# A gap of 32 bytes between two blocks of attention weights, so that a placing transfer has 32 runs of 2048 bytes in place of 16 of 4096

## The chip, the cores and the metric

The kernel runs on one core of a Trainium2 chip. The metric is the device time of one execution in microseconds (us). Five engines run their own instruction streams and meet at semaphores: PE (TensorE, matrix products), DVE (VectorE), ACT (ScalarE), POOL (GpSimd, here the issuer of gathers) and SP (SyncE, here the issuer of plain transfers). Sixteen DMA engines move what SP and POOL issue.

## The reference

One layer of attention on the edges of a graph (6250 nodes, 200,000 edges sorted by `dst`), with a residual and a layer norm. In the function, `src = edges[:, 0]` is the tensor that the kernel sorts by, and each edge attends among its own eight heads:

```python
Q = (x @ Wq.T + bq).reshape(-1, 8, 32)          # K and V alike
scores = jnp.einsum('ehd,egd->ehg', Q[src], K[tgt]) * scale
attn = softmax(scores, axis=-1)                 # over g: 8 x 8 weights for each edge
msg = jnp.einsum('ehg,egd->ehd', attn, V[tgt]).reshape(-1, 256)
msg = msg + edge_emb[edge_types]
messages = segment_sum(msg @ Wo.T + bo, src, num_segments=6250)
out = layernorm(x + messages)
```

## The kernel before, in words

The kernel has four stages. The first counts edges by node. The second sorts them by source node and writes K and V of every node to a table in HBM (`kv_tab`). The third, the loop, does the attention, and the fourth adds the residual and the norm.

Sorted edges are padded so that every eight slots (a block) belong to one node. A super tile has 128 blocks of eight slots; there are 239 (`NS`). On chip a partition holds one slot of each of 8 groups (`TPS`), so 128 partitions are 16 blocks (`BLK`) of eight partitions. The engines work on several super tiles at a time, one step of each per turn of the loop; the loop is unrolled ten times (`UNROLL`) and in each engine the order of the steps is written out by hand in its `body`.

For super tile s the steps are:

- POOL gathers 8 x 128 rows of K and V into one of five buffers of `kv` (L819), and waits for `valued` of the super tile that used the buffer before.
- DVE transposes K (`kt`, L1016), PE makes scores (`ps`, L905), DVE transposes them (`sx`, L1060) and takes off the maximum (L1075), ACT takes the exponentials (`ex`, L862), DVE sums them (`den`, L1054) and inverts.
- DVE writes the weights `at` (L1084): two blocks of 512 elements a partition, one for each value of `odd`. The two are the same weights under two masks (`rm` carries the mask `own`): a block of eight partitions keeps its weights in the one and has zeros in the other. Block `odd` is meant for even or odd blocks of partitions. `at` is a single buffer: before the write DVE waits for `spread`, that is, until the placing of the super tile before has landed.
- SP places them (`spread_out`, L777): it waits for `weighed` (L771), then issues eight transfers of 16 partitions each, from `at` to the block diagonal of `ad`. Transfer n takes partitions 16 n to 16 n + 15 and writes blocks 2 n and 2 n + 1 of `ad`; the masks make everything off the diagonal zero. `ad` has two buffers. Each transfer is 64 KB.
- PE multiplies `ad` with V (`values`, L921; 128 matrix instructions in the trace) when all eight transfers have landed (`spread` at 128), into `po`. Its end, `valued`, releases DVE's transpose `mt` (L1027), SP's next use of that half of `ad`, and POOL's next gather into that buffer.
- PE sums blocks by node (L954) and projects (L964), ACT copies, and SP stores the rows (`sums`, `firsts`, L764 and L765). SP also loads the Q rows of a window (`q_win`, L754) and, every fifth super tile, the indices (`slot_idx`, L745).

Order in SP's `body` for the turn of s: Q window of s + 3, store of s - 5, placing of s - 1, then, in every fifth turn, the indices. In DVE's: `mt` of s - 3, `den` of s - 1, scores of s, `at` of s - 1, `kt` of s + 1. In PE's: scores of s, sums of s - 3, Q of s + 2, projection of s - 4, values of s - 2.

Of the kernel before, what the change touches and what calls it, by code (L numbers as in the profile page):

```python
# [21 lines left out]
FP32 = mybir.dt.float32  # L22
# [7 lines left out]
P = 128  # L30
# [4 lines left out]
H = 8  # L35
# [12 lines left out]
TPS = SLOTS  # L48
# [4 lines left out]
RING = 5  # L53
# [21 lines left out]
def build(nc, x, src, dst, kind, wq, bq, wk, bk, wv, bv, emb, wo, bo, out):  # L75
    with ExitStack() as ctx:
        def sb(name, shape, dt=FP32, c=ctx):
            return c.enter_context(nc.sbuf_tensor(name, shape, dt))

        def sem(name):  # L80
            return ctx.enter_context(nc.semaphore(name))
# [52 lines left out]
        with ExitStack() as c1:  # L134
# [21 lines left out]
            @block.sync  # L156
            def _(sp):
                for n, a in enumerate((src, kind, dst)):
                    sp.dma_start(field[0:EP, n, :], a.rearrange("(p e) -> p e", p=EP)).then_inc(fields_in, 16)
                    if n == 0:  # L160
                        sp.wait_ge(fields_in, 16)
                for i, w in enumerate((wq, wk, wv)):
                    sp.dma_start(wl[:, 2 * i:2 * i + 2, :], w.rearrange("(c p) f -> p c f", p=P)).then_inc(weights_in, 16)
                sp.dma_start(wol[:, :], wo).then_inc(weights_in, 16)
                for i, b in enumerate((bq, bk, bv)):
                    sp.dma_start(bias[:, i * HD:(i + 1) * HD], b.unsqueeze(0).to_broadcast([P, HD])).then_inc(bias_in, 16)
                sp.dma_start(bo_row[:, :], bo.unsqueeze(0)).then_inc(bias_in, 16)
# [511 lines left out]
        with ExitStack() as c3:  # L679
# [8 lines left out]
            ex = sb("ex", [P, 2, TPS, H, H], FP32, c3)  # L688
            den = sb("den", [P, TPS, H], FP32, c3)
            rm = sb("rm", [P, 2, TPS, H], FP32, c3)  # L690
            at = sb("at", [P, 2, TPS, H, H], FP32, c3)
            ad = sb("ad", [P, 2, BLK, TPS * H * H], FP32, c3)
            mt = sb("mt", [P, 2, HD + KINDS], FP32, c3)
            member = sb("member", [P, 2, P], FP32, c3)
# [14 lines left out]
            spread = [sem(f"spread{r}") for r in range(RING)]  # L709
# [12 lines left out]
            def has(s):  # L722

                return not isinstance(s, int) or 0 <= s < NS

            def late(s, first):

                return not isinstance(s, int) or s >= first

            def uses(i, k, ring, n):  # L730

                return n * (UNROLL // ring * i + k // ring + 1)

            def before(i, k, lag):

                return i + (k - lag) // UNROLL, (k - lag) % UNROLL

            @block.sync
            def _(sp):
                def load(m, c):  # L740

                    if isinstance(m, int) and m * HALF_RING >= NS:
                        return
                    to = slice(c * HALF_RING, (c + 1) * HALF_RING)
                    sp.dma_start(slot_idx[:, to, :], slot_dst[bass.ds(m * (HALF_RING * SUP), HALF_RING * SUP)]  # L745
                                 .rearrange("(s p j) -> p s j", p=P, j=TPS)).then_inc(idx_in[c], 16)

                def load_q(s, k):

                    if late(s, 2):  # L750
                        sp.wait_ge(q_made, s - 1)
                        sp.sem_inc(pass_sp, 1)
                    at = sp.value_load(window_at[0:1, bass.ds(s, 1)], min_val=0, max_val=NT * P)
                    sp.dma_start(q_win[:, k % 2, :], q_rows[bass.ds(at, P), :]).then_inc(q_in[k % 2], 16)  # L754

                def store(s, k):

                    sp.wait_ge(rows_ready, s + 1)
                    sp.sem_inc(pass_sp, 1)
                    if late(s, 1):  # L760
                        sp.wait_ge(sums_out, 32 * s)
                        sp.sem_inc(pass_sp, 1)
                    at = sp.value_load(window_at[0:1, bass.ds(s, 1)], min_val=0, max_val=NT * P)
                    sp.dma_start(sums[bass.ds(at + 1, P), :], rows[:, k % 2, :]).then_inc(sums_out, 16)  # L764
                    sp.dma_start(firsts[bass.ds(s, 1), :].rearrange("s (a b) -> s a b", a=8),  # L765
                                 rows[P - 1:P, k % 2, :].rearrange("p (a b) -> p a b", a=8)).then_inc(sums_out, 16)

                def spread_out(s, k):

                    sp.wait_ge(weighed, s + 1)  # L770
                    sp.sem_inc(pass_sp, 1)  # L771
                    if late(s, 2):
                        sp.wait_ge(valued, 2 * s - 2)
                        sp.sem_inc(pass_sp, 1)
                    for n in range(BLK // 2):
                        r = slice(2 * SLOTS * n, 2 * SLOTS * (n + 1))
                        sp.dma_start(ad[r, k % 2, 2 * n:2 * n + 2, :],  # L777
                                     at[r, :, :, :, :].rearrange("p b j g h -> p b (j g h)")).then_inc(spread[k % RING], 16)

                def body(i, k):  # L780
                    s = UNROLL * i + k
                    if has(s + 3):
                        load_q(s + 3, (k + 3) % UNROLL)
                    if has(s - 5):
                        store(s - 5, (k - 5) % UNROLL)
                    if has(s - 1):
                        spread_out(s - 1, (k - 1) % UNROLL)
                    if k % HALF_RING == HALF_RING - 1 and has(s):
                        sp.wait_ge(k_turned, 2 * s + 2)
                        sp.sem_inc(pass_sp, 1)  # L790
                        load(2 * i + k // HALF_RING + 2, k // HALF_RING)

                load(0, 0)
                load(1, 1)
                sp.wait_ge(ad_clear, 2)
                for s in range(-3, 0):
                    body(-1, s + UNROLL)
                for k in range(UNROLL):
                    body(0, k)
                with sp.Fori(*LOOPS) as i:  # L800
                    for k in range(UNROLL):
                        body(i, k)
                for s in range(LOOPS[1] * UNROLL, NS + 5):
                    body(s // UNROLL, s % UNROLL)
                sp.wait_ge(sums_out, 32 * NS)
# [190 lines left out]
            def _(dve):  # L996
# [22 lines left out]
                def body(i, k):  # L1019
                    s = UNROLL * i + k  # L1020
                    now, old, new = has(s), has(s - 1), has(s + 1)
                    par, was = k % 2, (k - 1) % 2
# [55 lines left out]
                    if old:  # L1078
                        dve.wait_ge(DCH, masked)
                        if late(s, 2):  # L1080
                            a, c = before(i, k, 2)
                            dve.wait_ge(spread[c % RING], uses(a, c, RING, 128))
                        for odd in range(2):
                            last = dve.tensor_tensor(at[:, odd, :, :, :], ex[:, was, :, :, :],  # L1084
                                                     rm[:, odd, :, :].unsqueeze(2).to_broadcast([P, TPS, H, H]), ALU.mult)
                        last.then_inc(weighed, 1)
                    if new:
# [6 lines left out]

                dve.memset(zero_c[:, :], 0.0).then_inc(zero_c_set, 1)
                body(-1, UNROLL - 2)
                body(-1, UNROLL - 1)
                for k in range(UNROLL):
                    body(0, k)
# [131 lines left out]
```

## Time and profile before

| what | us |
| --- | --- |
| median of three runs | 3620.43 |
| lowest and highest of them | 3606.22, 3623.99 |
| the profiled execution | 3631.41 |
| span in its profile, first to last instruction | 3629.4 |
| share of the span with PE, DVE, ACT, POOL busy | 68%, 76%, 51%, 58% |
| loop, from the first placing transfer to the last value product | 709.6 to 3520.2 |

The profile is one execution with every instruction of the compute engines, every issue of a transfer and every packet of the DMA engines. A group is named by its line, engine and operation, with `out<-in` for the tiles; SPq is an issue or a wait of SP's queue. A wait is put down to what released it. An issue's duration is the time that the issuing queue spent on it, and not that of the data.

### The profile page before, as it was taken

What the parts mean: (1) busy time and instruction counts of PE and PEld (TensorE: products, weight loads), DVE (VectorE), ACT (ScalarE), POOL (GpSimd) and SP (SyncE); (2) the same over time, 40 slices, a digit from 0 to 9 for tenths busy, and PEclk for the clock granted to TensorE, in tenths of its full rate; (3) what the DMA queues carried; (4) which work ended last, traced back from release to release, by engine and by line L of the source; (5) the groups of instructions that cost most, each with busy time, mean ns of one, the idle gap of its engine ahead of it and who ended that gap; (6) DMA issues with size and microseconds to landing.
All of it is one profiled execution on the core that took longest, in us unless ns stands there. A gap on an engine that the chain in (4) does not pass through costs nothing. (4 is left out here: it accounts for less than half of the span.)

```text
span 3629.4 us, 136681 instructions
## 1 busy us (share of the span) xinstructions
PE 2469.1 (68%) x51693; PEld 2082.5 (57%) x51693; DVE 2742.7 (76%) x4277; ACT 1861.8 (51%) x5630; POOL 2112.7 (58%) x2028
## 2 busy tenths in 40 slices
PE   7957301377777777777777777777777776777860
PEld 7933201266666666666666666666666665666650
DVE  8999998677777777776777777777777767778854
ACT  0012300466565666665666665666656655667740
POOL 0013200477666766676767666776676666767736
PEclk9999755589888988888889888998898888989985
DMA  1053100488878877887778777888788878874443
GB/s 37 0 177 115 68 0 0 123 243 232 219 220 222 232 218 215 225 232 209 223 216 236 219 215 211 235 225 224 217 229 223 219 216 228 222 197 73 76 76 85
DMA packets 362255, 639.69 MB, mean 176 GB/s; under 512 B 123939, under 2 KB 219090, under 8 KB 361436
## 3 DMA queue, kind: packets, MB, share of 16 engines
q0 software_dynamic: 157264, 419.68, 41.9%
q1 hardware_dynamic: 190940, 200.51, 20.6%
q8 instruction: 450, 7.37, 0.9%
q10 hardware_dynamic: 13360, 10.16, 0.8%
q14 instruction: 241, 1.97, 0.2%
HBM read 546.59 MB, written 49.59 MB: 164 GB/s over the span
## 5 line engine op out<-in xcount | busy, mean ns | idle before, releaser
L819 POOL DMA_INDIRECT kv<-kv_tab,slot_idx x1912 | 1977.4, 1034 | 1094.0 <-issue 553.6
L921 PE MATMUL po<-ad,kv 128*32 128x128 f32 x30592 | 1116.1, 314 | 480.8 <-DMA ad<-at 464.5
L921 PEld LDWEIGHTS po<-ad,kv 128*32 128x32 f32 x30592 | 1049.7, 129 | 527.3 <-issue 520.8
L862 ACT ACTIVATE ex<-sx 32x128 f32<-32x128 f32 x3824 | 1176.3, 308 | 255.4 <-DVE sx L1075 211.9
L840 ACT ACTIVATE qd<-qt 32x256 f32<-32x256 f32 x956 | 395.9, 414 | 535.7 <-DVE qt L1009 352.1
L1016 DVE STREAM_TRANSPOSE kt<-kv 128x1024 f32<-128x1024 f32 x478 | 565.3, 1218 | 13.2 <-DMA kv<-kv_tab,slot_idx 13.2
L905 PE MATMUL ps<-kt,qd 128*32 128x64 f32 x15296 | 384.0, 228 | 203.2 <-issue 137.7
L905 PEld LDWEIGHTS ps<-kt,qd 128*32 128x32 f32 x15296 | 310.3, 113 | 269.5 <-issue 256.3
L1084 DVE TENSOR_TENSOR at<-ex,rm 128x512 f32<-128x512 f32 x478 | 308.9, 686 | 186.4 <-DMA ad<-at 185.7
L1027 DVE STREAM_TRANSPOSE mt<-po 128x256 f32<-128x256 f32 x239 | 105.7, 442 | 387.2 <-PE po L921 370.3
L1054 DVE TENSOR_REDUCE den<-ex 128x64 f32<-128x512 f32 x239 | 253.7, 1062 | 25.1 <-issue 12.8
L1060 DVE STREAM_TRANSPOSE sx<-ps 128x512 f32<-128x512 f32 x239 | 167.5, 701 | 135.0 <-PE ps L905 130.2
L1067 DVE TENSOR_REDUCE mx<-sx 128x64 f32<-128x512 f32 x239 | 220.1, 921 | 0.0
L562 DVE TENSOR_TENSOR keys<-keys 128x1024 f32<-128x1024 f32 x161 | 197.4, 1226 | 5.5
L563 DVE TENSOR_TENSOR keys<-keys 128x1024 f32<-128x1024 f32 x161 | 196.1, 1218 | 0.0
L954 PE MATMUL pb<-member,mt 128*128 128x128 f32 x956 | 176.5, 309 | 25.6 <-issue 8.1
L935 PE MATMUL pq<-q_win,taker 128*128 128x256 f32 x478 | 180.4, 461 | 19.6 <-DMA q_win<-q_rows 19.4
L196 PE MATMUL hist<-oh_hi,oh_lo 125*128 125x49 bf16 x1600 | 163.2, 278 | 21.0 <-DVE oh_lo L245 20.5
L196 PEld LDWEIGHTS hist<-oh_hi,oh_lo 125*128 125x128 bf16 x1600 | 156.6, 150 | 27.5 <-DVE oh_lo L245 27.0
L847 ACT ACTIVATE nodes_t<-pb 128x256 f32<-128x256 f32 x239 | 91.6, 383 | 154.9 <-PE pb L955 149.9
L954 PEld LDWEIGHTS pb<-member,mt 128*128 128x128 f32 x956 | 133.7, 202 | 58.9 <-issue 55.6
L964 PE MATMUL py<-wot,nodes_t 128*128 128x128 f32 x956 | 166.1, 298 | 0.5 <-ACT rows L854 0.5
(181 smaller groups left out, 2270.2 us busy)
## 6 DMA issues: line engine op xcount, KB each, us to landing
ad<-at SPq DMA_DIRECT2D x1912, 64.0 KB
kv<-kv_tab,slot_idx POOLq DMA_INDIRECT x1912
q_win<-q_rows SPq DMA_DIRECT2D x239, 128.0 KB
sums<-rows SPq DMA_DIRECT2D x239, 64.0 KB
kv_tab<-qkv SPq DMA_DIRECT2D x49, 256.0 KB, 2.0
q_rows<-zero ACTq DMA_DIRECT2D x1, 6528.0 KB, 28.2
firsts<-rows SPq DMA_DIRECT2D x239, 0.5 KB
sums<-zero ACTq DMA_DIRECT2D x1, 3264.0 KB, 11.4
```

The lines of the kernel that those rows point to most:

```text
L196: last = pe.matmul(hist[:, 0:NT], oh_lo[0:EP, par, :, k], oh_hi[0:EP, par, :, k], start=False, stop=False, skip_group_check=True)
L562: tick(dve.tensor_tensor(to_lo, lo, hi, ALU.min))
L819: gp.indirect_dma_start(out=kv[:, r, j, :], out_offset=None, in_=kv_tab, in_offset=bass.IndirectOffsetOnAxis(ap=slot_idx[:, k, j:j + 1].bi ...
L840: last = act.activation(qd[r, k % 2, :, H * q:H * q + H], qt[r, :, :], ACT.Copy)
L862: last = act.activation(ex[32 * q:32 * q + 32, k % 2, :, :, :].rearrange("p (f i) g h -> p i f g h", i=BT)[:, x], sx[32 * x:32 * x + 32, k ...
L905: last = pe.matmul(ps[32 * i:32 * i + 32, k % 2, half, :, SLOTS * b:SLOTS * b + SLOTS], qd[:, k % 2, BPT * (BT * half + i) + b, :], kt[:, ...
L921: last = pe.matmul(po[32 * x:32 * x + 32, k % 2, P * half:P * half + P], kv[:, k % RING, j, HD + g * DH:HD + (g + 1) * DH], ad[:, k % 2, : ...
L954: pe.matmul(pb[:, c * P:(c + 1) * P], mt[:, k % 2, c * P:(c + 1) * P], member[:, k % 2, :], start=True, stop=True)
L1016: dve.transpose(kt[:, half, :, :, :].rearrange("p i g r -> p i (g r)"), kv[:, k % RING, BT * half:BT * half + BT, 0:HD]).then_inc(k_turned, 1)
L1054: summed_up = tick(dve.tensor_reduce(den[:, :, :], ex[:, was, :, :, :].rearrange("p j g h -> p j h g"), AX.X, ALU.add))
L1067: most = tick(dve.tensor_reduce(mx[:, :, :], sx[:, par, :, :].rearrange("p (f g) c -> p f c g", f=2), AX.X, ALU.max))
L1084: last = dve.tensor_tensor(at[:, odd, :, :, :], ex[:, was, :, :, :], rm[:, odd, :, :].unsqueeze(2).to_broadcast([P, TPS, H, H]), ALU.mult)
```

## The change

The buffer `at` gets eight more elements (32 bytes) behind each block of 512: a partition's row goes from 1024 elements to two rows of 520. DVE writes the first 512 of each row, through a view that has the old shape, and the transfers read the first 512 of each. In `at` the two blocks of a partition no longer touch; in `ad`, where they are written to, they still do. The number of transfers, their bytes, their partitions and the waits around them stay.

```diff
-            at = sb("at", [P, 2, TPS, H, H], FP32, c3)
+            at = sb("at", [P, 2, TPS * H * H + H], FP32, c3)
...
                         sp.dma_start(ad[r, k % 2, 2 * n:2 * n + 2, :],
-                                     at[r, :, :, :, :].rearrange("p b j g h -> p b (j g h)")).then_inc(spread[k % RING], 16)
+                                     at[r, :, 0:TPS * H * H]).then_inc(spread[k % RING], 16)
...
                         for odd in range(2):
-                            last = dve.tensor_tensor(at[:, odd, :, :, :], ex[:, was, :, :, :],
+                            last = dve.tensor_tensor(at[:, odd, 0:TPS * H * H].rearrange("p (j g h) -> p j g h", j=TPS, g=H), ex[:, was, :, :, :],
                                                      rm[:, odd, :, :].unsqueeze(2).to_broadcast([P, TPS, H, H]), ALU.mult)
```

## Rows read from the trace of the kernel before

**Rows 1.** The page: span, section 1 (busy us, share, instructions).

```profile
span 3629.4 us, 136681 instructions
...
PE 2469.1 (68%) x51693; PEld 2082.5 (57%) x51693; DVE 2742.7 (76%) x4277; ACT 1861.8 (51%) x5630; POOL 2112.7 (58%) x2028
```

**Rows 2.** Tile ad: duration ns min/median/max, first and last start us.

```profile
L921 PE MATMUL po<-ad,kv x30592: 269/273/423, 718.5 to 3520.2; 128*32 128x128 f32 x200
L777 SPq DMA_DIRECT2D ad<-at x1912: 515/589/2313, 709.6 to 3512.9; - x192
```

**Rows 3.** Waits of all engines: us in total, times, longest us.

```profile
PE po L921 <- DMA ad<-at: 464.5, 194, 5.4
DVE mt L1027 <- PE po L921: 370.3, 189, 8.9
...
DVE at L1084 <- DMA ad<-at: 185.7, 133, 4.0
```

**Rows 4.** Waits of SP's queue.

```profile
SPq L771 <- DVE at L1084: 393.5, 211, 10.1
```

**Rows 5.** Timeline from 2006.2 us: start us, us, engine, line, [idle <-releaser].

```profile
2009.01 1.29 DVE L1084 TENSOR_TENSOR at<-ex,rm 128x512 f32<-128x512 f32 x2
...
2010.55 5.86 SPq L777 DMA_DIRECT2D ad<-at  x8
...
2019.52 1.36 DVE L1084 TENSOR_TENSOR at<-ex,rm 128x512 f32<-128x512 f32 x2
...
2019.72 5.35 PE L921 MATMUL po<-ad,kv 128*32 128x128 f32 x128 [2.07 <-DMA ad<-at]
...
2025.67 0.45 DVE L1027 STREAM_TRANSPOSE mt<-po 128x256 f32<-128x256 f32 x1 [2.51 <-PE po L921]
...
2030.62 0.69 DVE L1084 TENSOR_TENSOR at<-ex,rm 128x512 f32<-128x512 f32 x1
```

**Rows 6.** Tiles rows, slot_idx, out_dram: issues by SP (columns of rows 2).

```profile
L764 SPq DMA_DIRECT2D sums<-rows x239: 342/348/594, 752.1 to 3527.5; - x120
...
L745 SPq DMA_DIRECT2D slot_idx<-slot_dst x48: 395/422/904, 672.8 to 3411.3; - x48
...
L1141 SPq DMA_DIRECT2D out_dram<-xs x5: 372/373/388, 3576.3 to 3625.2; - x5
L1142 SPq DMA_DIRECT2D out_dram<-xs x1: 368/368/368, 3625.6 to 3625.6; - x1
```

**Rows 7.** DMA from 229.6 to 230.5 us; by queue: packets, MB, share of engines.

```profile
DMA packets 144, 0.26 MB, mean 291 GB/s; under 512 B 16, under 2 KB 16, under 8 KB 144
...
q1 hardware_dynamic: 144, 0.26, 75.3%
```

**Rows 8.** DMA from 656.5 to 660 us.

```profile
DMA packets 144, 1.05 MB, mean 300 GB/s; under 512 B 16, under 2 KB 16, under 8 KB 16
...
q1 hardware_dynamic: 144, 1.05, 72.3%
```

**Rows 9.** DMA from 709.6 to 3520.2 us.

```profile
q0 software_dynamic: 151017, 404.21, 52.3%
q1 hardware_dynamic: 159658, 172.73, 23.5%
```

**Rows 10.** Busy time by window.

```profile
core 0: us, PE busy (x) PEld busy (x) DVE busy (x) ACT busy (x) POOL busy (x), PEclk, DMA share, GB/s
709.60:3520.20 2810.60, 2109.59 (x49310) 1807.07 (x49314) 2067.04 (x3654) 1748.52 (x5461) 1951.46 (x1887) 0.87 0.77 209
...
2010.50:2019.70 9.20, 6.95 (x205) 6.03 (x196) 7.33 (x14) 7.51 (x25) 5.12 (x6) 1.00 0.67 161
```

**Rows 11.** Groups of instructions, 709.6 to 3520.2 us: busy us, mean ns, idle before.

```profile
L819 POOL DMA_INDIRECT kv<-kv_tab,slot_idx x1887 | 1952.4, 1035 | 829.9 <-issue 546.3 <-PE po L921 283.3 <-remote 0.3
...
L1084 DVE TENSOR_TENSOR at<-ex,rm 128x512 f32<-128x512 f32 x476 | 307.6, 686 | 186.4 <-DMA ad<-at 185.7
```
## Prediction

> **What bounds the kernel now.** I read the page first: in a span of 3629.4 us no engine is busy throughout (DVE 76%, PE 68%, POOL 58%) [rows 1]. So it is bound by a chain between engines, or by the engines in turn, and not by one of them. The stretch that the change touches is long. The tile view of ad gives its first placing transfer at 709.6 us and its last value matmul at 3520.2 [rows 2]: 2810.6 us for 239 super tiles, 11.76 us each, 77% of the span. Before it lie counting and sorting, behind it the norm; neither holds a placing transfer.
>
> Which wait ends last inside a super tile? The waits, longest first, say that the values (PE po) stood 464.5 us behind the placing transfer, 194 times; the transpose of their result (DVE mt) 370.3 us behind those values; and DVE's at, which overwrites the single buffer of weights, 185.7 us behind the transfer, 133 times [rows 3]. SP waits 393.5 us, 211 times, for at [rows 4]. The reader is to see a ring in these four rows: at is written, SP issues eight transfers, they land, at may be written again. One turn can be followed in the timeline [rows 5]: at from 2009.01 to 2010.30, eight issues from 2010.55 to 2016.41, the values released by the landing at 2019.72, the next at at 2019.52. That turn took 10.51 us and the next one, to 2030.62, 11.10, against a mean of 11.76. Nearly all of it is placing: 5.86 us of issue and some 3.2 us from the last issue to the landing. A second ring runs landing, values (5.35 us from 2019.72), mt at 2025.67, DVE's work up to at in 2030.62; it holds the same placing.
>
> So a placing that lands later by d makes the loop longer, though not by 239 d: at stands behind it in 133 of 239 super tiles (0.56) and the values in 194 (0.81) [rows 3]. I take the mean of the two, 0.68, as the share of d that is felt; its ends are 0.56 and 1.
>
> **The change, part by part.** *DVE.* at still writes two blocks of 512 contiguous elements per partition; only the second starts 32 bytes later. Its row, 686 ns on average [rows 11], stays; I price it at nothing. No row shows another cost or gain of a start that is 32 bytes off; if there is one of a tenth, 0.07 us for each of the two instructions, it lies in the first ring. The buffers behind at move by 64 bytes; nothing is priced for that either.
>
> *SP's issue.* The number of issues stays at eight a super tile. One takes 589 ns in the median (515 the shortest) [rows 2]. Now its source has two runs in each of 16 partitions. What a second run costs an issue is not in the trace for this form; other transfers bound it [rows 6]. The stores of the output have up to 13 runs a partition and take 373 ns, the one with one run 368: 5 ns more. The indices, with five runs of 32 bytes a partition, take 422 against 348 for the sums with one: 74 ns more. Nearest in size of run and in a fixed address is the output, so I take 10 ns, 0.08 us for eight; the upper end is 0.6 us. Below: all other issues here take 0.35 to 0.42 us, and nothing in the profile says why 16 runs of 4096 take 589. If it were the form of 16 single runs that is slow, the new form could be faster by 589 - 348 = 241 ns, 1.9 us for eight. No row gives a reason for that, so it is a rival and no term.
>
> *The runs themselves.* Two quiet stretches price a run. From 229.6 to 230.5 us a store of 128 runs of 2048 bytes goes out: 75.3% of 16 engines for 0.9 us is 10.84 us of engine time, over 128 runs 84.7 ns each, with the 16 small end marks counted in [rows 7]. From 656.5 to 660 it is 128 runs of 8192: 72.3% of 16 for 3.5 us, 316 ns each [rows 8]. The line between gives 162 ns for 4096 (an estimate from these two), so two runs of 2048 cost 169: 8 ns more. An engine has eight placing runs a super tile; if only the last counts it is 0.008 us, if all add up 0.06; I take 0.03.
>
> *The turn between queues.* The gathers of kv go over the same engines on another queue: in the loop they hold 52.3% of the engines, SP's queue 23.5% [rows 9]. 404.21 MB are 98,684 runs of 4096 bytes; 0.523 x 16 x 2810.6 us over these is 238 ns of engine time for 4 KB of gather. A placing transfer was one run per engine; now it is two, and between them an engine may serve a gather run. That costs nothing if the two go out together, 0.24 us if the last transfer's second run alone waits, and 8 x 0.24 = 1.9 us if every transfer waits and all waits add up. The last is far off: in the placing stretch 2010.5 to 2019.7 the engines are busy for 0.67 of the time [rows 10], so an engine that fell behind catches up between two issues. A gather is on the engine 0.52 of the time: 0.52 x 0.24 = 0.12 us is my value. Against that stands a rule of the Trainium skill, "DMA: Bandwidth & Descriptors", section "Queues, rings and completion order": an engine changes queues only between packets, and a packet holds several descriptors. By it the two runs could leave together and this term would be nothing; no row read here shows the order on one engine.
>
> *Sum.* 0.08 + 0.03 + 0.12 = 0.23 us later in a super tile; 0.23 x 0.68 x 239 = 37 us. The profiled execution took 3631.4 us (2.0 around its span) and would take 3669; it lies 0.3% above the median of the runs, 3620.4, which gives 3658. I say 3660. The slower ends together, 0.6 + 0.06 + 0.24 = 0.9 us at 0.68, give 146 us, 3767.
>
> **The rivals.**
>
> *No change that can be told.* Under 0.5%, 18 us, a measurement of this kernel can't tell from no change. If the two runs go out together and the issue stays as long, 0.03 us is left, 5 us: 3625. For it: the price of runs is nearly the same, the bytes are the same, and the output's rows show hardly any cost of more runs. Nor need the transfer change on its writing side, where the two blocks still lie side by side; should it not be split at all, it ends here too.
>
> *Faster by SP.* Place: the eight issues of L777. If an issue falls towards the 348 ns of the sums, up to 1.9 us of a turn go. The gathers then stop it: POOL needs 1035 ns for one and sits 546.3 us in issue over 1887 of them, 0.29 us each [rows 11], so eight take 10.6 us, and no more than 11.76 - 10.6 = 1.16 us can be had: 277 us, 3343. It decides as soon as an issue falls by more than the 0.15 us of the other two terms over eight, 19 ns. Against it: runs in larger number never went with a shorter issue in [rows 6].
>
> *Faster on the engines.* Smaller runs hold an engine for 85 and not 162 ns, so that other work fits between, and the end of a placing transfer may pass one gather run earlier: 0.24 x 0.68 x 239 = 39 us, 3581. Against it: the bytes of a transfer are the same, and its last run ends last. "Perfetto Trace Analysis" of the Trainium skill, section "DMA Optimizations", says that splitting may let work end sooner where engines are generally idle; here they are 0.77 busy in the loop [rows 10], so the trace doesn't meet its condition. [...]
>
> *Much slower.* Every transfer loses a turn and the waits add up: 2.0 us, 325 us at 0.68, 3945. Against it is the idle third of the engines.
>
> **How the numbers follow.** A little slower, 0.40; no change, 0.30; faster on the engines, 0.17; faster by SP, 0.08; much slower, 0.05. Faster by over 0.5% is then 0.25, within it 0.30, slower 0.45. The time is that of the first, 3660, whose own range is 3640 to 3767. The range takes in the first three, 0.87: from a little under 3581 to 3767, so 3565 to 3770.
>
> **What would show it.** In the profile after, the bytes of SP's queue stay, its packets rise by 16 x 1912 = 30,592 and their share of the engines by under a point: the split is made. The median of L777 tells the issue term: 589 to 610 ns is mine, under 570 SP's rival. The time from the last issue to the values tells the turn: some 3.2 us before, 3.3 to 3.4 by my sum. PE's wait for ad, 464.5 us, and DVE's, 185.7, should grow by some tens of microseconds in all, at's own 686 ns not at all. I am wrong if packets don't rise, if L777 moves by more than 20 ns either way, or if at or the gathers change their own durations.

## The result, and the profile after

The changed kernel took 3650.69 us in the median of four runs (3638.18 to 3654.47), the kernel before 3622.21 beside it (3606.22 to 3631.17). The ratio is 1.0078, with a 95% interval of 1.0049 to 1.0108: slower by 28 us. The forecast was 3660, slower by some 40.

First the page of the kernel after: the span, the busy times and SP's queue (packets, MB, share of the 16 engines), and below them SP's queue on the page before.

```profile
span 3636.4 us, 136681 instructions
...
PE 2483.1 (68%) x51693; PEld 2094.6 (58%) x51693; DVE 2742.2 (75%) x4277; ACT 1863.3 (51%) x5630; POOL 2109.1 (58%) x2028
...
q1 hardware_dynamic: 221532, 200.51, 20.7%
```

```profile
q1 hardware_dynamic: 190940, 200.51, 20.6%
```

The busy times are those of before to a percent, at's own instructions take 686 ns and the gathers 1033 (686 and 1035 in [rows 11]). What the change was to do is there to the packet: SP's queue has 221,532 packets and not 190,940, which is 30,592 or 16 x 1912 more, with the same 200.51 MB. So the profile lists each of the two runs as a packet of its own. Then the tile view of ad (duration min/median/max in ns) and the waits (us in total, times, longest) of the kernel after:

```profile
L921 PE MATMUL po<-ad,kv x30592: 269/273/423, 718.1 to 3526.6; 128*32 128x128 f32 x200
L777 SPq DMA_DIRECT2D ad<-at x1912: 585/595/2363, 709.0 to 3520.5; - x192
```

```profile
PE po L921 <- DMA ad<-at: 472.2, 194, 5.5
...
DVE at L1084 <- DMA ad<-at: 188.3, 137, 3.6
```

Against [rows 2] the median of an issue has gone from 589 to 595 ns and the shortest from 515 to 585. The shortest tells more than the median, which hides one issue in eight: before, the issues well under 589 were nearly all the first of their group of eight, and after there are none. Taken by its place over all 239 groups, the first issue has a median of 538 ns before and 634 after, the seven others 587 to 591 before and 589 to 595 after; the eight medians add up to 4.66 us before and 4.79 after, 0.12 us more. (Numbers by place, and the medians over groups below, are worked out from all 239 groups of a trace; no single view prints them.) The whole row, from the start of the first issue to the end of the eighth, is longer than that sum, since single issues take up to 2.3 us: 5.75 us in the median before, 5.81 after. One group after, in the timeline (start us, us, engine, line), and its first issue alone:

```profile
2005.30 1.29 DVE L1084 TENSOR_TENSOR at<-ex,rm 128x512 f32<-128x512 f32 x2
...
2006.85 6.11 SPq L777 DMA_DIRECT2D ad<-at  x8
...
2016.97 1.29 DVE L1084 TENSOR_TENSOR at<-ex,rm 128x512 f32<-128x512 f32 x2 [1.05 <-DMA ad<-at]
...
2017.17 2.15 PE L921 MATMUL po<-ad,kv 128*32 128x128 f32 x36 [2.54 <-DMA ad<-at]
...
2018.52 0.67 SPq L777 DMA_DIRECT2D ad<-at  x1
```

This is the ring of [rows 5]. In these two turns both parts are longer after: the row of issues (6.11 us against 5.86) and the time from the end of the last issue to the values (4.21 against 3.31). Single turns scatter, so the comparison needs all of them. Over the groups whose values waited more than 0.1 us (199 before, 196 after), the median time from the first issue to the values went from 9.92 to 10.01 us, and that from the end of the last issue to the values stayed, 4.17 and 4.16. Each of these medians is good to some 0.1 us (by drawing the groups anew, that of before lies between 4.08 and 4.25 with 95%). The waits for ad [rows 3] grew by 7.7 us for PE and 2.6 for DVE, in a profile whose span is but 7.0 us above that of before: the profiled execution was the fastest of its four, and that of before (3631.41) was slower than all four beside it, so this pair shows little of the 28 us.

### The profile page after: what moved, and what is told of

It reads as the page before. It is cut to its first block and busy times, and to the rows that moved or that the text cites. A ratio compares the mean times of both kernels' runs of the same rounds, so it can differ in the third digit from the quotient of the medians.

```text
span 3636.4 us, 136681 instructions
## 1 busy us (share of the span) xinstructions
PE 2483.1 (68%) x51693; PEld 2094.6 (58%) x51693; DVE 2742.2 (75%) x4277; ACT 1863.3 (51%) x5630; POOL 2109.1 (58%) x2028
## 3 DMA queue, kind: packets, MB, share of 16 engines
q1 hardware_dynamic: 221532, 200.51, 20.7%
## 5 line engine op out<-in xcount | busy, mean ns | idle before, releaser
L921 PEld LDWEIGHTS po<-ad,kv 128*32 128x32 f32 x30592 | 1060.7, 130 | 529.9 <-issue 522.3
```

Source lines behind the costliest of these rows:

```text
L921: last = pe.matmul(po[32 * x:32 * x + 32, k % 2, P * half:P * half + P], kv[:, k % RING, j, HD + g * DH:HD + (g + 1) * DH], ad[:, k % 2, : ...
```

## The experiments

Three theories were put against each other: SP's issue is longer and the ring hands that on; an engine serves a gather run between two runs of a placing transfer (the turn); or the buffers simply lie elsewhere (the layout). All ratios are to the kernel before on the same chip.

**The change again.** No edit.

> The changed kernel once more, against the kernel before on one chip, for a tighter ratio. Three theories of the 28 us. Issue: SP needs longer for a placing transfer with two runs a partition (shortest L777 515 ns before, 585 after; median 589 and 595), some 0.08 us in eight, and the ring hands it on whole. Turn: between two runs an engine serves a gather run. Layout: the buffers behind at lie 64 bytes further on, or the second run starts 32 bytes off. All three expect 1.008 here (1.005 to 1.011).

Measured: 1.0098 (1.0074 to 1.0122), medians 3672.98 and 3634.15. The loss is there again, 36 us by the ratio. The shortest issue is again 585 ns:

```profile
L777 SPq DMA_DIRECT2D ad<-at x1912: 585/596/2646, 709.8 to 3562.0; - x192
```

**The layout alone.**

```diff
             at = sb("at", [P, 2, TPS, H, H], FP32, c3)
+            gap_only = sb("gap_only", [P, 2 * H], FP32, c3)
```

> The kernel before with an unused buffer of 64 bytes a partition behind at: the blocks touch, a transfer has 16 runs of 4096, and all later buffers lie where the change puts them. Issue and turn: 1.000 (0.997 to 1.003), shortest L777 515. Layout: 1.008.

Measured: 1.0018 (0.9999 to 1.0038); the first issue has a median of 538 ns as before. The shift of 64 bytes is not the loss; that it costs nothing at all, the interval does not quite say.

**A delay on SP, and nothing else.**

```diff
                         sp.wait_ge(valued, 2 * s - 2)
                         sp.sem_inc(pass_sp, 1)
+                    for _ in range(2):
+                        sp.sem_inc(pass_sp, 1)
```

> The kernel before with two more semaphore increments on SP ahead of the eight issues, some 0.06 us each by their spacing in the trace, 0.12 us a super tile, 29 us over 239; the transfers are untouched. Issue: the ring hands a delay of SP on, so 1.005 to 1.008. Turn: engines that are behind set the landing, and SP's delay is lost in it: 1.000 to 1.002. Layout: 1.000 to 1.002.

Measured: 1.0065 (1.0043 to 1.0088), 24 us. From the end of at to the first issue the median went from 0.243 to 0.368 us, a delay of 0.125. With the transfers untouched, the same time on SP costs nearly what the change costs.

**Sixteen runs a partition.**

```diff
-            at = sb("at", [P, 2, TPS, H, H], FP32, c3)
+            at = sb("at", [P, 2 * TPS, H * H + H], FP32, c3)
...
-                        sp.dma_start(ad[r, k % 2, 2 * n:2 * n + 2, :],
-                                     at[r, :, :, :, :].rearrange("p b j g h -> p b (j g h)")).then_inc(spread[k % RING], 16)
+                        sp.dma_start(ad[r, k % 2, 2 * n:2 * n + 2, :].rearrange("p b (j x) -> p (b j) x", x=H * H),
+                                     at[r, :, 0:H * H]).then_inc(spread[k % RING], 16)
...
-                            last = dve.tensor_tensor(at[:, odd, :, :, :], ex[:, was, :, :, :],
+                            last = dve.tensor_tensor(at[:, odd * TPS:(odd + 1) * TPS, 0:H * H].rearrange("p j (g h) -> p j g h", g=H), ex[:, was, :, :, :],
```

> A gap of 32 bytes behind every 64 elements: a transfer is 256 runs of 256 bytes, 16 a partition, the bytes and the eight issues as before. Turn: up to 15 gather runs between the runs of a transfer in place of one, so at least five times the loss, 1.04 or more. Issue: what SP needs goes with the form (two dimensions) and not with the number of runs, so 1.008 as for the change, and a little more for the engines' own cost, some 7 ns a run by the two quiet stretches, 0.1 us a transfer on an engine: 1.008 to 1.02.

Measured: 1.0535 (1.0503 to 1.0566), 194 us, where the turn theory had 1.04 or more and the issue theory at most 1.02. Here the turn theory was right and the issue theory missed. The tile view, the waits, and SP's queue from 709.6 to 3520.2 us say where it is:

```profile
L777 SPq DMA_DIRECT2D ad<-at x1912: 587/617/2582, 709.4 to 3725.3; - x192
```

```profile
PE po L921 <- DMA ad<-at: 614.4, 201, 6.3
...
DVE at L1084 <- DMA ad<-at: 326.9, 159, 4.8
```

```profile
q1 hardware_dynamic: 568190, 158.64, 28.4%
```

The issue is longer in all eight places now (median 617 ns; the medians by place add up to 4.93 us, 0.27 more than before). The other part is new: from the last issue to the values 4.80 us pass (205 groups) and not 4.17, 0.63 more. 0.27 + 0.63 = 0.90 us in each of 239 super tiles is 215 us, near the 194. SP's queue holds 28.4% of the engines and not 23.5% in the same window [rows 9]. In the loop a placing packet takes 244 ns in the mean with 4096 bytes, 124 with 2048 and 22.6 with 256; so the packets of one engine's share of a transfer take 244 ns whole, 248 in two runs and 361 in sixteen. Eight times the 117 ns more is 0.94 us, enough for the 0.63 without any turn; that turns add nothing is not shown. With two runs the same sum is 8 x 4 ns = 0.03 us, too little to be seen in the medians here.

**Only the first transfer split.**

```diff
+                        to = slice(0, 3, 2) if n == 0 else slice(2 * n, 2 * n + 2)
-                        sp.dma_start(ad[r, k % 2, 2 * n:2 * n + 2, :],
+                        sp.dma_start(ad[r, k % 2, to, :],
```

> The buffers of the kernel before, no gap; only the first of the eight transfers is split, on its writing side: its two blocks go to blocks 0 and 2 of ad in place of 0 and 1 (so the weights of that block reach the wrong sums; the work is the same). Issue: in the change the first issue of a group rose most (shortest L777 515 to 585, the others' median 589 to 595), so nearly the whole loss is back: 1.005 to 1.008, as the delay of 0.12 us gave. Turn: an eighth of the loss, 1.001.

Measured: 1.0068 (1.0047 to 1.0090), 25 us. One split transfer of eight costs most of what eight do (1.0078 and 1.0098); by the turn theory it would have been an eighth. Its issue alone, in the timeline, beside the tile view:

```profile
2001.52 0.67 SPq L778 DMA_DIRECT2D ad<-at  x1
```

```profile
L778 SPq DMA_DIRECT2D ad<-at x1912: 521/591/2330, 709.7 to 3552.5; - x192
```

Over all groups the first issue has a median of 672 ns, the others 583 to 591 as before; the sum is 4.79 us.

**All but the first split.**

```diff
+                        to = slice(2 * n - 1, 2 * n + 2, 2) if n > 0 else slice(2 * n, 2 * n + 2)
-                        sp.dma_start(ad[r, k % 2, 2 * n:2 * n + 2, :],
+                        sp.dma_start(ad[r, k % 2, to, :],
```

> The opposite: the first transfer whole, the seven others split in the same way (to blocks 2n-1 and 2n+1). Issue: seven times some 5 ns, 0.035 us in a super tile: 1.001 to 1.003, and a shortest L777 of 515 again. Turn: seven eighths of the loss, and the last transfer is among them: 1.007 to 1.010.

Measured: 1.0063 (1.0045 to 1.0081), 23 us. The issue theory expected 1.001 to 1.003 and missed: the first transfer, whole again, did not get its 515 back.

```profile
L778 SPq DMA_DIRECT2D ad<-at x1912: 578/595/2102, 709.3 to 3542.0; - x192
```

By place the first has a median of 594 ns, the second 626, the rest 592 to 596; the sum is 4.79 us again, 0.12 above before. So what was wrong is where in the group the time would fall. That SP needs it and that it is felt fits all the same: three ways to put 0.12 to 0.13 us on SP (this, the one before, the bare delay) gave 1.0063, 1.0068 and 1.0065. Taken alone this run would fit the turn theory nearly as well; it is the run before that speaks against it.

**A longer delay on SP.**

```diff
+                    for _ in range(8):
+                        sp.sem_inc(pass_sp, 1)
```

> Eight semaphore increments in place of two ahead of the issues: 0.49 us a super tile, 117 us over 239. If the ring hands on as large a share as it did of 0.12 us (24 of 29 us, 0.8), 1.026; by the prediction's share of 0.68, 1.022; by the issue theory handing on all, 1.032. By the turn theory SP's delay is partly lost: under 1.015.

Measured: 1.0172 (1.0148 to 1.0197), 63 us of 117. Less was handed on than any share foreseen by the issue theory. From the end of at to the first issue 0.49 us more pass in the median; from the first issue to the values 0.23 us fewer (medians of 9.69 and 9.92 over the groups whose values waited). 0.49 - 0.23 = 0.26 us, 62 us over 239 super tiles, about what the run cost. The part made good lies in SP's own row (5.65 us against 5.75) and behind it (4.06 against 4.17); that the engines have less queued when SP starts later would explain it and is not shown. For the short delay the same balance leaves 0.125 - 0.08 = 0.04 us, 10 us against 24 measured: medians good to 0.1 us can't settle so small a step.

**Two of eight on ACT.** The experiments say that SP's row of issues is in the ring, so it is worth making it shorter.

```diff
-                    for n in range(BLK // 2):
+                    for n in range(BLK // 2 - 2):
...
+                def place_rest(s, k):
+                    act.wait_ge(weighed, s + 1)
+                    if late(s, 2):
+                        act.wait_ge(valued, 2 * s - 2)
+                    for n in range(BLK // 2 - 2, BLK // 2):
+                        r = slice(2 * SLOTS * n, 2 * SLOTS * (n + 1))
+                        act.dma_start(ad[r, k % 2, 2 * n:2 * n + 2, :],
+                                      at[r, :, :, :, :].rearrange("p b j g h -> p b (j g h)")).then_inc(spread[k % RING], 16)
...
                     if has(s):
                         exps(i, k, s)
+                    if has(s - 1):
+                        place_rest(s - 1, (k - 1) % UNROLL)
```

> The kernel before with the last two of eight placing transfers issued by ACT, behind its exponentials, while SP issues six. Issue: SP's part ends 2 x 0.63 us earlier; ACT comes free about 3.9 us behind the end of at (5.10 us from 2010.69 in the timeline, at ended at 2010.30: 5.5 us) and needs some 1.2 us for two, so the last issue comes at 6.1 to 6.7 us or, where ACT starts its exponentials earlier, at 5.1; against 6.1 before. Between 0.97 and 1.01. Turn: no change, 1.00.

Measured: 0.9746 (0.9714 to 0.9779), 3545.87 against 3638.04 us. It beats both kernels. The wait and the timeline:

```profile
PE po L932 <- DMA ad<-at: 336.4, 155, 4.5
```

```profile
2015.82 3.83 ACT L862 ACTIVATE ex<-sx 32x128 f32<-32x128 f32 x12 [0.58 <-DVE sx L1086]
...
2017.23 4.72 SPq L777 DMA_DIRECT2D ad<-at  x6
...
2019.41 0.52 ACTq L874 DMA_DIRECT2D ad<-at  x1
...
2019.66 0.31 ACT L862 ACTIVATE ex<-sx 32x128 f32<-32x128 f32 x1
...
2019.96 0.64 ACTq L874 DMA_DIRECT2D ad<-at  x1
2019.98 0.94 ACT L862 ACTIVATE ex<-sx 32x128 f32<-32x128 f32 x3
```

The wait of the values for ad falls from 464.5 us [rows 3] to 336.4. In the timeline ACT issues at 2019.41 and 2019.96 while the last four of its sixteen exponentials are still to run (one at 2019.66, three at 2019.98) and while SP is at its six: the two rows of issues run side by side, and ACT need not have finished its work first, as the expectation had it. It is so in 237 of the 239 super tiles: four exponentials are left at ACT's first issue. The row of eight, SP's and ACT's together, ends 4.33 us after its start in the median, and the values come 9.19 us after it, where they came after 9.92.

**Three of eight on ACT.** The same with 3 for 2.

> Three of the eight placing transfers issued by ACT, SP five, on the kernel before. With two on ACT the time was 0.975 and SP's last issue still ended some 1 us behind ACT's in most super tiles. Issue: one more on ACT evens the two out, a last issue some 0.5 us earlier, of which about 0.7 is felt: 0.95 to 0.97. Turn: what is left is the engines' own, and nothing more comes: 0.975.

Measured: 0.9751 (0.9726 to 0.9775): no more than with two. The issue theory, with 0.95 to 0.97, missed; 0.975 is what the turn theory had. SP's row ends 0.36 us before ACT's in the median where it ended 1.0 us after, and from the start of the first issue to the end of the last 4.07 us pass and not 4.33. Most of these 0.26 us are gone before the values: they come 9.12 us after the first issue (147 groups) and not 9.19 (158), and after the last issue 4.97 and not 4.88. With two transfers moved, the row of issues is hardly what sets the landing any more.

**The change on two of eight on ACT.** The edits of the change and of the kernel with two on ACT together.

> The change on the kernel with two transfers on ACT. Issue: SP's six still end last and its first issue is 0.1 us longer, so the loss stays but for the part of the placing that no longer binds: 0.978 to 0.985 of the kernel before, 1.003 to 1.010 of the one with two on ACT. Turn: placing now shares the engines more tightly and the loss grows: 0.985 to 1.00 of the kernel before.

Measured: 0.9804 (0.9783 to 0.9826) of the kernel before, 1.006 of the kernel with two on ACT by the two ratios (taken on two chips, so the intervals of both go into it: 1.002 to 1.010). SP's shortest issue is 585 ns again and ACT's 592. The loss of the change is still there, as the issue theory had it; the turn theory's 0.985 or more missed.

**Half the bytes.**

```diff
-                        sp.dma_start(ad[r, k % 2, 2 * n:2 * n + 2, :],
-                                     at[r, :, :, :, :].rearrange("p b j g h -> p b (j g h)")).then_inc(spread[k % RING], 16)
+                        sp.dma_start(ad[r, k % 2, 2 * n:2 * n + 1, :],
+                                     at[r, 0:1, :, :, :].rearrange("p b j g h -> p b (j g h)")).then_inc(spread[k % RING], 16)
```

> Each placing transfer moves one block of a partition and not both: 16 runs of 2048 bytes, half the bytes, in the form with one run (the odd blocks of ad stay zero, so half of the sums are left out). It tells what an issue of 589 ns is made of. Issue: it is SP's own work for a transfer of this form, so the median of L777 stays at 585 to 592 and the time falls only by what the engines gain, 0.985 to 1.00. If the issue is held up by the bytes of the transfers before it: a median under 560 and a time of 0.96 to 0.98.

Measured: 0.9584 (0.9560 to 0.9608), with the issue untouched:

```profile
L777 SPq DMA_DIRECT2D ad<-at x1912: 516/589/2392, 711.0 to 3361.6; - x192
```

So the median of 589 ns does not come from the bytes. The time fell all the same, and by more than the issue theory gave: from the last issue to the values 3.06 us pass (181 groups) and not 4.17. The engines' part of a placing is in the ring as much as SP's.

**A gap of 2048 bytes.**

```diff
-            at = sb("at", [P, 2, TPS * H * H + H], FP32, c3)
+            at = sb("at", [P, 2, TPS * H * H + TPS * H * H], FP32, c3)
```

> The change with a gap of 2048 bytes in place of 32: the second run starts at a multiple of 2048 bytes behind the first, and everything behind at lies 4096 bytes further on. Issue and turn: the same loss as the change, 1.0065 to 1.010. Layout, if the start 32 bytes off cost the part of the change's loss that SP's 0.12 us doesn't explain (0.3%): 1.005 to 1.007, below the change.

Measured: 1.0097 (1.0071 to 1.0123), the loss of the change with its 32 bytes, above the 1.005 to 1.007 of the layout theory. So a start 32 bytes off is not seen to cost anything.

**The profiles taken together.** Five of these profiles differ only in the split and in where the buffers lie: the kernel before and the one with the layout alone have whole transfers, the change, in both its profiles, and the gap of 2048 bytes have two runs in all eight. With two runs the median row of issues is 0.08 us longer (95% interval 0.02 to 0.16); over the groups whose values waited (398 and 589) the time from the first issue to the values is 0.15 us longer (0.04 to 0.23), and the time from the last issue to the values 0.01 us shorter (0.13 shorter to 0.10 longer). What the split adds is in the row of issues; up to some 0.1 us behind it can't be told from nothing.

## Why the prediction came out as it did

**The bound.** Right. Placing is in the ring: a bare delay on SP costs time, half the bytes save it, and a second issuer saves 2.5%.

**SP's issue.** The mechanism was right and the term too small: 0.08 us were foreseen (10 ns for each of eight), 0.12 us measured. The step that failed took the stores of the output as the nearest rows [rows 6] and spread the cost evenly over the eight. By place it is 96 ns on the first issue and 2 to 5 on the others. The sign given for it, a median of L777 between 589 and 610 ns, came true at 595 and would have told the wrong story, 6 ns for each of eight; the shortest issue told the right one.

**The runs and the turn.** 0.03 and 0.12 us were foreseen, 0.15 together. The time from the last issue to the values did not grow, 4.17 and 4.16 us, and over the five profiles a growth of more than 0.10 is outside the interval. So the turn of a gather run between two runs was not seen, and its term of 0.12 us was the one that was wrong. The runs' own price was 4 ns a pair by the packets (244 and 248) where 8 were estimated; 0.03 us in a super tile can be neither shown nor ruled out. The sign given for both was read from one turn, 3.2 us [rows 5], which lies well under the median of 4.17. The rule of the Trainium skill that was set against the turn ("DMA: Bandwidth & Descriptors", section "Queues, rings and completion order": queues change between packets, and a packet holds several descriptors) could have had it at nothing. The outcome agrees, 4.17 and 4.16, but not the way to it: the profile lists each run as a packet of its own, 30,592 more. The order on one engine is in no row here.

**The share that is felt.** 0.68 was taken from two counts of waits. The delay of 0.125 us handed on 24 of 30 us (0.8, with an interval from about 0.5 to 1.1), the one of 0.49 us 63 of 117 (0.54, from 0.46 to 0.61). The long delay was felt less than 0.68 has it. Whether the share falls with the length of the delay is not shown: the two intervals overlap between 0.5 and 0.6.

**The sum.** 0.23 x 0.68 = 0.156 us a super tile was foreseen; 28 to 36 us over 239 are 0.12 to 0.15. That 0.156 came out so near was in part luck: an issue term too small by 0.04 offset a part of engine terms of 0.15 of which at most 0.1 can be there. SP's 0.12 us, put there by other means, cost 23 to 25 us in three runs: most of the 28 and 36 us, and not all.

**The rivals.** The rival of no change is ruled out by the second measurement, 1.0074 at the least. SP's faster issue did not come, nor did work that fits between smaller runs: the time after the last issue did not fall by the 0.24 us that this rival had. The mechanism of the slowest case, that smaller runs cost more and add up on the engines, is seen at sixteen runs, 0.63 us a super tile, and is too small to be seen at two.

**What stays open.** Why a transfer with two runs costs SP its time at the first issue of a group, and why a whole transfer that leads seven split ones pays too (594 ns, not 538), is not settled; no experiment looked into SP. Nor is it settled whether the change costs up to 0.3% beyond SP's part: 1.0098 and 1.0097 for a gap against 1.0063 to 1.0068 for 0.12 us put on SP by other means, with intervals that overlap, and 1.0018 for the layout, which is not clear of nothing. That rest is 10 us, 0.04 us a super tile. The 0.03 us by which the packets of two runs take longer would be enough for most of it, if all of it is felt; this is an estimate from the packets' mean times and was not tried.

## What to carry to other kernels

A group of transfers issued in a row is judged by the place in the group: a median over all of them hides what the first one pays. Here splitting eight transfers in two runs of 2 KB cost the issuing queue 0.12 us and the engines nothing that can be seen above some 0.1 us; in a ring that waits for the landing of the last transfer, SP's part is most of the loss. Where eight issues of 0.59 us stand in such a ring, a second issuer was worth more (2.5%) than the shape of the transfer (0.8 to 1.0%), and moving a third transfer to it brought nothing more: by then the time behind the last issue grew as the row shrank.

## What the runs showed that was not expected

An issue of 64 KB between two buffers on chip takes 589 ns and one of 32 KB also 589, where the stores of 128 rows take 348 [rows 6]. These are medians, and single issues take up to 2.3 us. The median does not depend on the bytes, and it rises by only 28 ns from 16 runs to 256.

ACT's issues go out while exponentials ahead of them in its program have yet to start, and these took no longer for it: 308 ns each, as before.

```profile
L862 ACT ACTIVATE ex<-sx 32x128 f32<-32x128 f32 x3804 | 1170.8, 308 | 259.3 <-DVE sx L1086 211.8 <-issue 5.0
```
